# Reordering the lead-in, one empty put, epsilon on VectorE, and two context products moved, in a two-layer gated block

**Profiler page.** How to read it: one execution, slowest core, us unless ns; L and a number is a source line. 1 busy time by engine, 2 the same in 40 slices (tenths; PEclk the granted TensorE clock), 3 DMA queues, 4 the chain that set the end, 5 groups by cost and what they waited for, 6 DMA issues and landing times.

```text
span 341.3 us, 7547 instructions
## 1 busy us (share of the span) xinstructions
PE 316.5 (93%) x2909; PEld 193.9 (57%) x2911; DVE 222.8 (65%) x537; ACT 195.0 (57%) x417; POOL 116.7 (34%) x209
## 2 busy tenths in 40 slices
PE   8878979989999999999978999999997899999996
PEld 3535733444444444344567677777796367666665
DVE  4998898888989889676334052233320867779665
ACT  3457598888988898687246732332336174512221
POOL 6477531426344333231656003344442211110000
PEclk9999999999999999999989999999998999999999
DMA  7947896931337006140341481000001300000101
GB/s 172 216 89 182 173 191 147 209 65 37 125 113 202 5 3 188 50 142 3 93 155 39 105 215 42 19 10 27 22 13 47 92 2 0 3 0 0 33 1 31
DMA packets 35827, 27.83 MB, mean 82 GB/s; under 512 B 5627, under 2 KB 33070, under 8 KB 35792
## 3 DMA queue, kind: packets, MB, share of 16 engines
q1 hardware_dynamic: 33965, 25.04, 29.3%
q0 software_dynamic: 1280, 1.88, 1.7%
q10 hardware_dynamic: 547, 0.44, 0.5%
HBM read 11.89 MB, written 5.26 MB: 50 GB/s over the span
## 4 chain that ended last, share of the span: by engine, by line
PE 70%; DVE 8%; SPq 5%; ACT 5%; issue 5%; DMA 3%; POOL 3%; another core or an unknown queue 1%; DVEq 0%; ACTq 0%; POOLq 0%
PE psum L1641 11%; PE psum L1835 11%; PE psum L1916 8%; PE psum L1904 4%; PE psum L1823 4%; PE psum L1583 4%; PE psum L1607 3%; PE psum L1773 3%; PE psum L1659 2%; DVE nmax L1174 2%; SPq L544 2%; PE psum L2019 2%; PE psum L1610 2%; PE psum L2011 1%; PE psum L1534 1%
## 5 line engine op out<-in xcount | busy, mean ns | idle before, releaser
L1174 DVE TENSOR_REDUCE nmax<-psum 128x2 f32<-128x1024 f32 (+2 forms) x88 | 103.1, 1214 | 13.2 <-PE psum L1583 8.6
L911 ACT ACTIVATE parts<-psum 128x512 f32<-128x512 f32 (+1 forms) x88 | 45.2, 568 | 8.4 <-PE psum L1607 8.0
L1835 PE MATMUL psum<-p_more,kcat 128*128 128x320 f32 (+2 forms) x160 | 40.2, 396 | 0.9 <-DVE p_more L1305 0.7
L795 POOL DMA_INDIRECT rows_back<-qcat,back_at x24 | 22.9, 953 | 49.7 <-ACT qcat L944 42.3
L1835 PEld LDWEIGHTS psum<-p_more,kcat 128*128 128x128 f32 x160 | 26.1, 190 | 9.1 <-issue 0.9
L1309 DVE TENSOR_TENSOR qcat<-psum,qk_r 128x320 f32<-128x320 f32 (+2 forms) x40 | 16.6, 422 | 22.3 <-ACT qk_r L952 17.2
L952 ACT ACTIVATE qk_r<-psum 128x320 f32<-128x320 f32 (+2 forms) x40 | 15.2, 384 | 26.0 <-PE psum L1835 22.4
L1641 PE MATMUL psum<-parts,v_aug 128*9 128x256 f32 (+1 forms) x352 | 28.2, 366 | 0.0
L1916 PE MATMUL psum<-h_t,kcat 128*128 128x512 f32 x60 | 28.1, 594 | 0.0
L1641 PE MATMUL psum<-qk_r,v_aug 128*9 128x256 f32 (+1 forms) x160 | 27.1, 370 | 0.0
L1607 PE MATMUL psum<-qcat,kcat 64*128 64x256 bf16 x256 | 24.7, 271 | 1.9 <-ACT p_more L911 0.8
(11 more groups left out here) (247 smaller groups left out, 643.0 us busy)
## 6 DMA issues: line engine op xcount, KB each, us to landing
kcat<-parts SPq DMA_DIRECT2D x18, 192.0 KB, 3.8
qcat<-parts SPq DMA_DIRECT2D x21, 128.0 KB, 3.5
kcat<-ones_b SPq DMA_DIRECT2D x8, 192.0 KB, 4.6
kcat<-in_L_ffn_wi_gate_dram SPq DMA_DIRECT2D x6, 256.0 KB, 4.2
kcat<-in_L_ffn_wi_up_dram SPq DMA_DIRECT2D x6, 256.0 KB, 4.4
kcat<-in_L_ffn_wo_dram SPq DMA_DIRECT2D x6, 256.0 KB, 5.3
parts<-in_L_ffn_w_dram SPq DMA_DIRECT2D x3, 512.0 KB, 5.5
rows_in<-zeros SPq DMA_DIRECT2D x1, 1290.0 KB, 5.9
```

Source lines behind the costliest of these rows:

```text
L795: pool.indirect_dma_start(out=rows_back[:, :], out_offset=bass.IndirectOffsetOnAxis(ap=back_at[0:m, e, t:t + 1], axis=0), in_=eo[0:m, e % ...
L911: act.activation(p_slots[u % NPT][:, 0:w], s2_bank(s2_place[u])[:, 0:w], ACT.Exp, scale=SCALE).then_inc(p_in, 1)
L1174: dve.tensor_reduce(dst[:, :, n * g:n * (g + 1)], src.rearrange("p (r q k) -> p r q k", r=PAR, q=n), AX.X, ALU.max, negate=True).then_inc( ...
L1835: ins = pe.matmul(gate_up_bank(i, m)[:, 0:end - first], w_t[e][:, m, f * P:(f + 1) * P], xs_t[:, e % 2, first:end], start=True, stop=True)
```

**Timings so far.**

| | before |
|---|---|
| time, median of 3 | 344.22 us |
| profiled execution: its own time / span | 343.09 / 341.3 us |
| TensorE (PE) busy | 316.5 us, 93% |
| VectorE (DVE) busy | 222.8 us, 65% |
| ScalarE (ACT) busy | 195.0 us, 57% |
| GpSimd (POOL) busy | 116.7 us, 34% |
| mean granted TensorE clock | 0.989 |
| chain that ended last: PE / DVE / SyncE's queue / ACT / DMA / POOL | 70 / 8 / 5 / 5 / 3 / 3% |

**Computes.**

```python
x = x + tanh(g_xattn[0]) * L0_xattn(layernorm(x), ctx_512)   # softmax(q k) v, causal, + softmax(qc kc) vc, then Wp
x = x + tanh(g_ffn[0])   * L0_ffn(layernorm(x))              # top 2 of 8 experts, capacity 160 per choice
x = x + tanh(g_xattn[1]) * L1_xattn(layernorm(x), ctx_512)   # one head, keys and values from the context
x = x + tanh(g_ffn[1])   * L1_ffn(layernorm(x))              # 8 dense experts, two of them weighted

def layernorm(x): return (x - mean) / sqrt(var + 1e-5)
```

**Modification.** SyncE's four pads of batch 1 are issued after batch 2's layouts (and the first row of maxima) instead of before both. ScalarE's cast of batch i-1's high part comes after the copy "xt" of batch i for batches 1 and 2, and GpSimd splits the first maxima ahead of its last batch's subtraction. One indirect DMA whose indices all lie out of bounds is issued ahead of the puts. Epsilon is added to the variance on VectorE, no longer on GpSimd. The last two of the eight context products move from ahead of the routed experts to the return, in place of four unread products; four unread products stand ahead of the first expert's transposes.

```diff
@@ SyncE
             lay_out_batch(1)
-            pad(1)
...
             for n in range(NPART):
                 sp.wait_ge(s1_free, turn_at[n] + 1)
...
                     sp.dma_start(dst, src).then_inc(mrow_in[n], 16)
                 if n == 0:
                     lay_out_batch(2)
+                    pad(1)
                 if n == 1:
                     lay_out_batch(3)
                     pad(2)
...
-            sp.wait_ge(put_out, 16 * 2 * NT)
+            sp.wait_ge(put_out, 16 * (2 * NT + 1))
@@ GpSimd
                 pool.wait_ge(stats_in[i], end)
-                link(pool.tensor_scalar(ln_rstd[:, tiles], ln_mv[:, tiles, 1], EPS, None, ALU.add))
                 pool.tensor_tensor(ln_rstd[:, tiles], ln_rstd[:, tiles], half_neg[:, tiles],
                                    ALU.pow).then_inc(rstd_in[i], 1)
...
+            const(pool.iota(put_none[:, :], pattern=[[0, 1]], base=int(FAR), channel_multiplier=0))
...
             for b in range(SPLIT_DVE, B):
+                if b == B - 1:
+                    split_max(0)
                 pool.wait_ge(high_act, b - SPLIT_DVE + 1)
...
-                if b == B - 1:
-                    split_max(0)
                 pool.wait_ge(mid_in, b - SPLIT_DVE + 1)
...
             pool.wait_ge(zeroed, 16 * N_ZERO)
+            pool.wait_ge(h_in[1], 1)
+            put_rows(0, put_none[:, :])
             pool.wait_ge(put_in, 1)
@@ ScalarE
                     act.activation(dst[:, QW + S:XW], src[:, :], ACT.Copy).then_inc(job_act, 1)
-                    if i > SPLIT_DVE:
+                    if i == B - 1:
                         act.wait_ge(job_act, taken_count(j))
                         take_high(i)
-                if (kind, i) == ("xt", SPLIT_DVE + 1):
-                    act.wait_ge(job_act, taken_count(job_at("ck", SPLIT_DVE)))
-                    take_high(SPLIT_DVE)
+                if kind == "xt" and i > SPLIT_DVE:
+                    act.wait_ge(job_act, taken_count(job_at("ck", i - 1)))
+                    take_high(i - 1)
...
+            for j in range(KV1_FIRST):          # KV1_FIRST = 6
+                take_context(j)
             routed_experts()
...
             for e in range(E):
                 take_weights1(e)
+            for j in range(KV1_FIRST, 2 * B):
+                take_context(j)
@@ VectorE
+            def padded_variance(i, first, end):
+                dve.tensor_scalar(ln_rstd[:, first:end], ln_mv[:, first:end, 1], EPS, None,
+                                  ALU.add).then_inc(stats_in[i], end - first)
@@ TensorE
+                pe.wait_ge(put_in, 2)
+                for _ in range(4):
+                    pe.matmul(bank(7), ones_b[:, 0:P], ones_b[:, 0:BANK], start=True, stop=True)
                 transpose_rows(0)
...
-            for j in range(2 * B):
+            for j in range(KV1_FIRST):
                 context(j)
...
             for e in range(E):
                 turn_weights1(e)
-            unread(4)
+            for j in range(KV1_FIRST, 2 * B):
+                context(j)
             pe.wait_ge(got_in[0][0], 16)
```

More of the change, by code:

```diff
@@ L185, in flamingo_gated_kernel @@
         put_at = sb("put_at", [P, 2, NT], U32)
+        put_none = sb("put_none", [P, 1], U32)
         rank_off = sb("rank_off", [P, NST])
@@ L422, in flamingo_gated_kernel @@
         FAR = 1.0e6
-        N_CONSTS = 14
+        N_CONSTS = 15
         DOWN_AFTER = 1
         KV1_BANK = [2, 3, 4, 5] * 2
+        KV1_FIRST = 2 * B - 2
         N_IN_LATE = 10
@@ L770, in _, with put_rows, put @@
                     rstd_group(1, *groups_of(1)[0])
-            def put(t, k):
+            def put_rows(t, where):
                 pool.indirect_dma_start(out=rows_in[0:E * SLOTS, :],
-                                        out_offset=bass.IndirectOffsetOnAxis(ap=put_at[:, k, t:t + 1], axis=0),
+                                        out_offset=bass.IndirectOffsetOnAxis(ap=where, axis=0),
                                         in_=h_rows[:, t, :], in_offset=None, bounds_check=last_slot,
                                         oob_is_err=False).then_inc(put_out, 16)
+            def put(t, k):
+                put_rows(t, put_at[:, k, t:t + 1])
             pool.wait_ge(zeroed, 16 * N_ZERO)
+            pool.wait_ge(h_in[1], 1)
+            put_rows(0, put_none[:, :])
             pool.wait_ge(put_in, 1)
@@ L1001, in _, with take_context @@
                 take_weights(n // 3, n % 3)
-            for j in range(2 * B):
+            def take_context(j):
                 act.wait_ge(kv1_full, j + 1)
@@ L1080, in statistics @@
                 for t in tiles:
-                    dve.bn_aggr(ln_mv[:, t, :], ln_stats[:, t, :]).then_inc(stats_in[i], 1)
+                    ins = dve.bn_aggr(ln_mv[:, t, :], ln_stats[:, t, :])
+                link(ins)
+                padded_variance(i, *groups_of(i)[s])
             def normalise(i, s, x):
@@ L1432, in row_statistics @@
                     for n in range(t + 1 - TPH, t + 1):
-                        dve.bn_aggr(ln_mv[:, n, :], ln_stats[:, n, :]).then_inc(stats_in[3], 1)
+                        ins = dve.bn_aggr(ln_mv[:, n, :], ln_stats[:, n, :])
+                    link(ins)
+                    padded_variance(3, t + 1 - TPH, t + 1)
             def add_values(t):
@@ L1879, in routed_experts @@
                             if e == 0:
-                                pe.wait_ge(kv1_act, 2 * B - 2)
+                                pe.wait_ge(kv1_act, KV1_FIRST)
                             pe.wait_ge(xt_in, e + 1)
@@ L1883, in routed_experts @@
                             pe.wait_ge(wt_in[0], 3 * E)
-                            pe.wait_ge(kv1_act, 2 * B)
                         if i >= 3:
@@ L1953, in context @@
             def context(j):
-                if j >= 4:
+                if j >= KV1_FIRST:
+                    pe.wait_ge(wt_in[1], max(e for e in range(E) if W1_BANK[e] == KV1_BANK[j]) + 1)
+                elif j >= 4:
                     pe.wait_ge(kv1_act, j - 3)
@@ L2015, in values1 @@
                 pe.wait_ge(p1t_in, t + 1)
+                if t == 0:
+                    pe.wait_ge(kv1_act, 2 * B)
                 if t >= 2:
```

**Outcome.** Change in run time: +2.6%.

The changed kernel took 353.53 us (median of 10 runs, 351.74 to 355.54). The ratio to the kernel before is 1.0255, with a 95% interval of 1.0227 to 1.0282: slower by 2.55%, or 8.8 us. The prediction was 347.9 us, in a range of 344.8 to 350.0.

The account below looks back on a forecast made before the run. TensorE, busy in fixed order from 42 us to the second pass's end, was taken as the bound: 344.2 + 5.0 (pads) - 1.0 (contexts) - 0.3 (epsilon) = 347.9 us, 8 times in 10 between 344.8 and 350.0.

Parts of the forecast that it names:

- the two gains set against it: Ahead of the first expert, two contexts moved out: -1.0 us; on a few chains, epsilon on VectorE: -0.3 us.
- The pads' term: Batch 1's first-pass scores: the unit waiting for the moved pads starts about 5.5 us later, entered as +5.0 us.
- the discount: At the unit waiting for the pads: first maxima some 0.6 us sooner, so it starts at 53.5, not about 54.
- Nothing catches up: Behind the waiting unit: the next maxima and batch 3's layouts hang on it, so the delay stays, +5 us.
- The casts bring the first maxima 0.6 us sooner: Before the second pass: the reordered casts may bring the first maxima some 0.6 us sooner, putting the unit at 53.5.
- Epsilon on VectorE: -0.3 us: On a few chains, adding epsilon on VectorE saves a handover's tenth or two: -0.3 us.
- The two contexts: -1.0 us: Ahead of the first expert's transposes: two contexts free 1.9 us, four unread products cost about 1.0; entered as -1.0 us.
- the rows' own loads: Ahead of the first expert: loads of its rows may end the rest of the contexts' gain; no size of their own.

**Why the prediction was wrong.**

The direction and its cause were right: the four pads (the writes of ones and zeros that a unit of TensorE waits for) moved behind the next batch's layouts stop TensorE. The size was not; 3.7 us were forecast and 8.8 measured. The terms that failed are the pads', half as large again as forecast, and the two gains set against it, of which nothing was left.

**The main cause is the pads.** The kernel before with only this one move ended 7.7 us later (ratio 1.0222, 1.0171 to 1.0272), and the changed kernel with only this one move undone came down from a ratio of 1.0255 to 1.0043, 7.3 us. TensorE stands for 6.2 us in front of the first unit of batch 1's first-pass scores, until the last pad lands at 56.6 us, while the second pass's next score products wait behind that unit in its fixed order. The chain was as predicted: twelve layouts issued first, the pads behind them, and 4.8 us from the last pad's issue to its landing.

**The pads' term was mis-sized, +5.0 us where it was 7.5.** From the issues and landings the unit was put at about 54, 6.2 us later than before; 0.6 was taken off for earlier first maxima, the 5.7 left were called about 5.5, and 5.0 entered. Counted from the second pass's first product, the unit came 6.3 us later, so the first reading had the wait right, and the discount and the rounding took 1.2 us off it. The rest, another 1.2 us, the prediction left out: the granted clock fell from 1.00 to 0.50 in the wait, at 53.5 us, and didn't rise until about 60.3, after nearly four microseconds of busy TensorE; up to the next masks, 8 us behind the wait, the 1.2 us were lost. In the kernel with only the pads moved, where the clock was low until 60.6 us, the unit came 6.6 us later and 2.0 us were lost behind it. So these two stalls cost their length and then some of the work behind them at half clock. "Nothing catches up" was right: from the second pass's later part to the first expert both kernels took 124.8 to 124.9 us.

**"The casts bring the first maxima 0.6 us sooner" failed in the whole change.** Alone (with the early split and the empty put) the casts did save 0.8 us between the first unit and the second pass in one execution. But with epsilon on VectorE the first unit starts about 1 us later: at 20.15 to 20.33 us in the three traces with it, and at 19.08 to 19.54 in the five without. The unit waits there for the last of a batch's query DMAs. It was issued at about the same time, at 15.4 to 15.6 us in the three and 15.1 to 15.5 in the five, but landed 4.7 to 4.8 us after its issue in the three and 3.9 to 4.1 in the five; why, the traces don't settle.

**"Epsilon on VectorE: -0.3 us" had the wrong sign.** The move was priced as handovers saved, and VectorE's own time left out. In the return VectorE adds the returned rows, takes the statistics and normalises, one after the other, and is what the rest waits for: in the whole change this stage, from the loads of the returned rows to the dense experts' first product, took 32.10 us instead of 31.29, and 32.13 with epsilon's move alone. With the pads put back, moving epsilon back too took the ratio from 1.0043 to 1.0005, and the mean time down by 1.4 us (nine and ten runs, standard error 0.4).

**"The two contexts: -1.0 us" failed in the whole change.** TensorE did save the products (1.95 us instead of 3.84). With the contexts moved alone, the first expert started 1.7 us sooner, counted from the early rows' slots (the places worked out for the first rows that GpSimd scatters). In the whole change two things took that back, counted likewise. TensorE, which stood 3.0 us in the routing ahead, began the contexts 1.1 us later (25.95 instead of 24.84). And the late rows' slots came 2.6 us later (23.40 instead of 20.82), so the loads of the expert's rows, which had been hidden behind the contexts, landed just as TensorE ended the four products that nobody reads; in the two traces with the pads put back TensorE waited 0.4 us for them. The stage kept its length. Of the 2.6 us, 2.1 are VectorE's longer waits (14.2 us in all instead of 12.1), above all two, of 3.6 and 3.1 us, for something the trace puts down to no engine. This pair was there in all three traces that hold casts, empty put and contexts together, whose late slots came after 23.2 to 23.4 us, and in none of the others (20.6 with the contexts alone, 21.6 with the casts and the put alone); what they wait for stays open. The prediction had named "the rows' own loads" as the limit, but not priced it. In the return, where the two contexts were priced at nothing, they cost 0.3 us when moved alone.

**The clock in the lead-in was not foreseen, and needs no part of the change.** The profiled execution of the changed kernel was 10.9 us longer than that of before, more than the 8.8 of the ratio. Its clock was at half from 19.4 to 26.2 us; it fell in the second of two waits of TensorE, of 1.4 and 2.2 us. Of eight traces two have no such fall there (one of them the kernel before), two one of about 3 us and four one of about 7, among them the kernel with only the contexts moved, whose lead-in is that of before. In 17 further executions of the kernel before the mean granted clock lay between 0.975 and 1.000. So the clock falls there without the change too; whether a part of it makes a fall likelier, eight traces can't tell. A comparison of one profile of each can be off by up to 2 us for it (the second pass began at 42.46 and at 44.66 us with one and the same lead-in). The Trainium skill (TensorE: Matmul & The Clock Gate, Part 1) says of a kernel's start that the number of products run at the low clock varies from run to run of one kernel; the trace of the kernel before and that with only the contexts moved differ likewise, some 19 us into the kernel.

By stages, as an estimate from single executions, the change adds 7.5 us by the pads and 0.8 in the return; some 0.2 us are left by epsilon's 1 us in the lead-in less the casts' 0.8, and nothing by the contexts ahead of the first expert. That is 8.5, beside 8.8 measured.

**What to carry to other kernels.**

On an engine with a fixed order, find the first instruction that waits for a transfer before moving that transfer behind others: here four writes, needed at 47.8 us, were put behind twelve of the same sizes (128 and 192 KB) whose first reader ran at 77.9. Price a stall of TensorE of several us as its length plus a loss at half clock behind it: here 1.2 and 2.0 us behind stalls of 6.2 and 6.5. An operation moved off one engine has to be priced on the engine that receives it, and work taken off the engine in front only counts up to the next thing that stage waits for.

**What the runs showed of the hardware that was not expected.**

The granted clock fell from 1.00 to 0.50 in the lead-in of six executions out of eight, in or just behind the second of two waits of TensorE, of about 1.4 and 1.4 to 2.3 us with a few products between them; in two executions it did not fall, with waits of 1.4 and 1.4 to 1.5 us. After the wait for the pads, of 6.2 and 6.5 us, it stayed at 0.50 for about 4 and 5 us of busy TensorE.

In the routing stage of every trace VectorE stood still once or twice for 2.1 to 3.6 us, and ScalarE for 2.2 to 2.3 us (7.5 in one trace) that overlapped one of these waits (the kernel before: 2.5 and 2.3 us near 172 us), with a releaser that the trace calls remote; in the changed kernel TensorE stood 3.0 us with them. Where these waits fall and how long they are differs between the kernels; what they wait for, the traces don't show.
